# An adaLN block with attention and a mixture of experts: the router's work moved into the attention's loop

## The chip, the cores and the metric

The kernel runs on one core of one Trainium2 chip. The metric is the device time of one execution in microseconds (us). Engines: TensorE (PE), VectorE (DVE), ScalarE (ACT), GpSimd (POOL) and SyncE (SP), which here only issues DMAs.

## The reference

The input x is 16 batches of 256 tokens of 128 numbers. Everything is float32.

```
mod = silu(c) @ wmod                       # six rows per batch: sa, ca, ga, sb, cb, gb
h = layernorm(x) * (1 + ca) + sa
Q, K, V = h @ Wq + bq, h @ Wk + bk, h @ Wv + bv      # 16 heads of 8
scores = Q K^T / sqrt(8) + Q . rel_table[clip(j - i + 64, 0, 128)]
x = x + ga * (softmax(scores) V @ Wo + bo)
h = layernorm(x) * (1 + cb) + sb
logits = silu(h @ rw1 + rb1) @ rw2 + rb2             # rw1 128x512, rw2 512x8
k_logits, k_index = top_k(logits, 2);  k_prob = softmax(k_logits)
for e in range(8):                                   # h: 4096 tokens
    out += weight_of_e * (silu(h @ w1[e] + b1[e]) @ w2[e] + b2[e])
x = x + gb * out
```

## The kernel before

The program is a sequence of blocks. In a block each engine has its own queue of instructions, issued in order, and the engines meet by semaphores only; a new block starts when all engines are through the last.

**attention** (38 to 466 us of the trace) works in 16 batches of 8 steps, a step being two heads (`PAIRS = 8`). In a step (b, p) PE computes the products of Q with the table of relative positions for a later step (`distances`, tile psDist), the transposes of P of the step before (`turn`, psT), the scores of the next step (`scores`, psS), in every second step the product with V (`weigh`), and one "job" of the batch (`project`ions q01, q23, k01, k23, v, y, and the transposes nh and t, all in psM). DVE adds the bias to the scores and takes the maxima (`maxima`, L749), takes the job out of psM (`take`), and copies the distances to `stage` (`put_out`, L699). ACT does four exps (`exps`, L417) and copies the transposed P (`gather`, L428). The relative bias needs a shear: SyncE writes `stage` to a scratch in HBM with rows of 320 and reads it back with rows of 319 (`dist_d`, `written`, `bias_in`). Distances run AHEAD = 5 steps ahead of their maxima.

POOL splits Q and K into a high and a low part (`stack`, L332 and L334, four times a batch), normalises the batch after next (`normalise`, nrm), widens 1/l for the softmax (`widen`, linvD), and splits one piece of the expert weights a batch (`split_piece`, `pair`). The pieces are loaded and stored by SyncE:

```
for b in range(B):
    if b > 0:
        store_piece(b - 1)          # waits for pair_done
    load_piece(b)                   # waits for pair_done too
    for n in range(PAIRS):
        write(b, n)                 # stage -> scratch, waits for dist_out
        read(*before(b, n))         # scratch -> bias, waits for written
```

Since SyncE's queue is in order, `write(b, 0)` and the read of slot 7 of batch b-1 stand behind `store_piece(b - 1)`.

**route** (466 to 580 us): eight chunks of 512 tokens. DVE normalises and modulates, PE does the product with rw1 (psU), ACT the Silu, PE the product with rw2 and the transposes, DVE chooses the two experts and the slot of each token, and POOL scatters the tokens' rows to `slots_d`, the list of each expert (`dispatch`, 64 indirect DMAs of 128 rows). At its end DVE makes the table of the expert tiles, and SyncE fills up the ends of the lists (L936).

**experts** (580 to 758 us) runs the tiles of 384 rows, **combine** (to 790 us) weighs and adds. Neither is changed.

## Time and profile before

| | us |
|---|---|
| median of 3 runs | 789.81 (786.6 to 789.86) |
| the profiled execution | 791.67 |
| its span | 789.9 |
| attention's loop, first exp to last | 38.2 to 458.8 |
| last exp to the experts' first DMA | 458.8 to 579.8 |

| busy share of the span | PE | DVE | ACT | POOL |
|---|---|---|---|---|
| | 84% | 72% | 75% | 48% |

The time of a run lies 1.8 us over the span of its profile. PE's busy time is made of modelled ends of pipelined matmuls, so that a full PE is not one at its peak. SPq is SyncE's queue of DMAs; its numbers are the time to issue, the landing is told apart. "Idle before" is what an engine waited ahead of an instruction, and for whom.

### The profile page before, as it was taken

To read this page: it belongs to the slowest core of one execution; us is meant where nothing else is said; L and a number is where in the kernel's file an instruction comes from. 1 tells how busy PE (TensorE), PEld (TensorE's weight loads), DVE (VectorE), ACT (ScalarE), POOL (GpSimd) and SP (SyncE) were. 2 spreads that over 40 slices of the span, in tenths; PEclk is the share of its full clock that TensorE was granted. 3 is DMA by queue.
4 is the path that set the end of the run, shared out by engine and by line. 5 is a ranking of instruction groups with operands and counts; after the bars stand their busy time and mean duration, and the time that the engine had idled before them with its cause. 6 is when DMAs were issued, how large, how long until landed. Compare 5 with 4: busy or idle time off the path is not lost. (4 is left out here: it accounts for less than half of the span.)

```text
span 789.9 us, 16946 instructions
## 1 busy us (share of the span) xinstructions
PE 661.5 (84%) x4706; PEld 476.9 (60%) x4706; DVE 572.2 (72%) x2074; ACT 592.3 (75%) x1727; POOL 378.1 (48%) x388
## 2 busy tenths in 40 slices
PE   4589899999999999999999768997319999999500
PEld 3366566666666666666766534453318989999500
DVE  5998779989889899889998666764106656566337
ACT  2178889999999999999999955552108888888432
POOL 2544445465445554555445110777701555555614
PEclk9579989999999999999999989999559999999955
DMA  6859969989998889998989700111345888889256
GB/s 165 254 178 273 245 208 293 297 251 281 274 286 281 264 273 274 279 282 269 306 276 279 247 12 0 51 54 54 131 143 185 279 277 267 278 267 295 71 149 170
DMA packets 189426, 172.18 MB, mean 218 GB/s; under 512 B 18115, under 2 KB 175588, under 8 KB 189334
## 3 DMA queue, kind: packets, MB, share of 16 engines
q1 hardware_dynamic: 184070, 162.54, 67.3%
q0 software_dynamic: 4832, 8.44, 3.1%
q8 instruction: 38, 0.62, 0.4%
q14 instruction: 54, 0.44, 0.2%
q10 hardware_dynamic: 432, 0.14, 0.1%
HBM read 97.94 MB, written 74.63 MB: 218 GB/s over the span
## 5 line engine op out<-in xcount | busy, mean ns | idle before, releaser
L417 ACT ACTIVATE P<-NS,nmax 128x256 f32<-128x256 f32 x512 | 254.3, 505 | 17.5 <-DVE nmax L749 17.2
L749 DVE CUSTOM_DVE_ANT_0 NS<-psS,bias 128x256 f32<-128x256 f32 x512 | 186.0, 419 | 31.4 <-PE psS L532 22.3
L543 PE MATMUL psT<-ident,P 128*128 128x128 f32 x1024 | 143.3, 284 | 6.0 <-ACT PT L428 6.0
L428 ACT ACTIVATE PT<-psT 128x512 f32<-128x512 f32 x256 | 136.9, 587 | 6.6 <-PE psT L543 6.5
L1297 POOL DMA_INDIRECT results_d<-y,row_u x87 | 85.9, 987 | 92.0 <-ACT y L1316 73.7
L543 PEld LDWEIGHTS psT<-ident,P 128*128 128x128 f32 x1024 | 112.5, 144 | 20.4 <-ACT P L417 5.6
L699 DVE COPY stage<-psDist 128x768 f32<-128x768 f32 x126 | 118.8, 943 | 3.0 <-PE psDist L520 2.9
L417 ACT ACTIVATION_READ_ACCUMULATOR P<-NS,nmax 128x1 f32 x512 | 100.7, 197 | 0.0
L1414 DVE TENSOR_TENSOR FL<-F,FH 128x384 fp32r<-128x384 f32 x116 | 61.9, 554 | 51.5 <-ACT FH L1330 51.5
L1322 ACT ACTIVATE F<-psH,b1T 128x384 f32<-128x384 f32 x116 | 66.2, 583 | 21.7 <-PE psH L1373 21.2
L966 POOL DMA_INDIRECT slots_d<-rows,slot_u x64 | 61.6, 962 | 43.0 <-DVE slot_u L1152 23.8
L508 PE MATMUL psM<-hT,Wqk 128*128 128x256 f32 x248 | 72.1, 415 | 3.3 <-ACT yT L434 3.3
L532 PE MATMUL psS<-Kst,Qst 32*128 32x256 f32 x512 | 65.4, 333 | 11.1 <-DVE nmax L749 10.9
L332 POOL TENSOR_TENSOR part<-xqk,lowQ 128x512 fp32r<-128x512 f32 x32 | 33.3, 1040 | 84.1 <-DVE xqk L690 84.0
L555 PE MATMUL psO<-PT,V 128*32 128x256 f32 x1024 | 69.9, 391 | 0.7 <-ACT PT L428 0.7
L690 DVE TENSOR_SCALAR xqk<-psM,bqk 128x256 f32<-128x256 f32 x124 | 54.1, 478 | 19.0 <-PE psM L508 19.0
L332 POOL TENSOR_TENSOR part<-xqk,lowK 128x512 fp32r<-128x512 f32 x32 | 33.3, 1040 | 68.3 <-DVE xqk L690 68.1
L520 PE MATMUL psDist<-Tst,Qst 32*128 32x192 f32 x504 | 60.7, 319 | 1.5 <-DVE stage L699 1.5
L520 PEld LDWEIGHTS psDist<-Tst,Qst 32*128 32x128 f32 x504 | 38.7, 190 | 35.9 <-issue 31.7
L532 PEld LDWEIGHTS psS<-Kst,Qst 32*128 32x128 f32 x512 | 38.7, 186 | 33.7 <-issue 19.0
L1330 ACT ACTIVATE FH<-F 128x384 fp32r<-128x384 f32 x116 | 58.1, 532 | 0.0
L508 PEld LDWEIGHTS psM<-hT,Wqk 128*128 128x128 f32 x248 | 44.2, 198 | 19.4 <-issue 6.6
(222 smaller groups left out, 1188.6 us busy)
## 6 DMA issues: line engine op xcount, KB each, us to landing
dist_d<-stage SPq DMA_DIRECT2D x128, 384.0 KB, 4.1
bias<-dist_d SPq DMA_DIRECT2D x256, 192.0 KB, 3.3
wUp<-pairs_d SPq DMA_DIRECT2D x29, 512.0 KB, 4.5
wDown<-pairs_d SPq DMA_DIRECT2D x29, 512.0 KB, 5.0
pairs_d<-pair SPq DMA_DIRECT2D x16, 512.0 KB, 3.1
x<-slots_d SPq DMA_DIRECT2D x29, 193.5 KB
raw<-in_L_ffn_w_dram SPq DMA_DIRECT2D x16, 256.0 KB, 3.6
y<-results_d SPq DMA_DIRECT2D x16, 256.0 KB, 5.2
```

The costliest lines, as they stand in the source:

```text
L332: then(pool.tensor_tensor(part[:], xqk[:, i, :, :], rep(low[:], 1, 2).broadcast_to([128, 2, S]), ALU.mult))
L417: act.activation(P[:, p % 2, h, q, :], NS[:, p % 2, h, q, :], ACT.Exp, scale=-1.0, bias=nmax[:, p % 2, k:k + 1], accum_out=lsum[:, b % 2, ...
L428: act.activation(PT[:, (p // 2) % 2, 2 * (p % 2) + h, :], psT[:, h, :], ACT.Copy)\
L508: mm = pe.matmul(bank[:, S * n:S * n + S], w[:, 128 * g:128 * g + 128], hT[:], start=True, stop=True)
L520: mm = pe.matmul(bank[:, h, S * q:S * q + RW], Qst[at, par, g, 128 * q:128 * q + 128], Tst[at, q, :], start=True, stop=True)
L532: mm = pe.matmul(psS[:, h, S * q:S * q + S], Qst[at, par, g, 128 * q:128 * q + 128], Kst[at, par, g, :], start=True, stop=True)
L543: mm = pe.transpose(psT[:, h, S * k + 128 * q:S * k + 128 * q + 128], P[:, p % 2, h, q, 128 * k:128 * k + 128], ident[:])
L555: mm = pe.matmul(psO[32 * a:32 * a + 32, 0:S], V[:, par, k, g, a, :, :].rearrange("p c d -> p (c d)"), PT[:, g % 2, a, S * k:S * k + S], s ...
L699: dve.tensor_copy(stage[:, p, :, :, :], bank[:].rearrange("p h (q c) -> p h q c", q=2)[:, :, :, 0:RW])\
L749: dve.tensor_tensor_reduce(NS[:, p % 2, h, q, :], psS[:, h, S * q:S * q + S], bias[:, p, h, q, :], 1.0, 3e38, ALU.add, ALU.min, nmax[:, p ...
L1297: pool.indirect_dma_start(out=results_d, out_offset=bass.IndirectOffsetOnAxis(ap=row_u[:, j, k:k + 1], axis=0), in_=y[:, j % 2, k, :], in_ ...
L1322: act.activation(F[:, k, :], psH[:, k % 2, 0:ET], ACT.Silu, bias=b1T[:, bass.ds(e, 1), k:k + 1].rearrange("p a k -> p (a k)"))\
```

## The change

The block `route` goes; a short block `tables` is left of it. Each batch is routed inside the attention's loop, two to five batches after its attention, and the loop runs five further rounds (LAST = 5) in which only routing is left. Steps get a second job next to the one in psM, an "extra", in the unused columns of psDist (`spare`).

```diff
-AHEAD = 5
+AHEAD = 6
 SLOTS = 8
+STAGES = 4
+RINGS = 4
+LAST = 5
+M_SLOTS = ((("q23", 1),), (("k01", 1),), (("k23", 1),), (("logits", -3), ("v", 1)),
+           (("y", -1), ("nh", 2)), (("u01", -2),), (("u23", -2),), (("q01", 2),))
+X_SLOTS = ((), (), (), (("turn", -2),), (("back", -2),), (("rows", -3),), (("t", -1),), (("rank", -4),))
...
-        stage = t("stage", [128, SLOTS, 2, 2, RW])
+        stage = t("stage", [128, STAGES, 2, 2, RW])
...
+            def normalise_again(r):
+                at = slice(2 * r, 2 * r + 2)
+                pool.wait_ge(measured, 2 * r + 2)
+                past(pool, x_full, so_far(X_DONE, r + 1, 3)[0] if r > 0 else 0)
+                then(pool.tensor_scalar(var2[:], mv2[:, :, 1], EPS, None, ALU.add))
+                then(pool.tensor_tensor(rstd2[:], var2[:], power[:], ALU.pow))
...
+            def mix(r, half):
+                pool.wait_ge(squashed, 2 * r + half + 1)
+                at = slice(2 * half, 2 * half + 2)
+                pool.tensor_tensor(th[:, at, :], z[:, at, :], th[:, at, :], ALU.mult).then_inc(mix_done, 1)
...
+            for b in range(B + LAST):
+                live = b < B - 1
+                if 0 <= b - 4 < B:
+                    keys(b - 4, 0)
...
+                    stack(b + 1, (b + 1) % 2, 0)
+                if 0 <= b - 1 < B:
+                    widen(b - 1)
+                if 0 <= b - 3 < B:
+                    mix(b - 3, 1)
...
+                    stack(b + 1, (b + 1) % 2, 1)
+                if 0 <= b - 4 < B:
+                    knock_out(b - 4)
+                if 0 <= b - 2 < B:
+                    normalise_again(b - 2)
...
+                    stack(b + 1, (b + 1) % 2, 2)
...
                     normalise(b + 2)
-                split_piece(b)
-                for i in range(2):
-                    stack(b + 1, (b + 1) % 2, 2 + i, job_no(JOB_SLOTS[4 + i], b))
...
+                if 0 <= b - 4 < B:
+                    keys(b - 4, 1)
...
+                    stack(b + 1, (b + 1) % 2, 3)
+                if 0 <= b - 4 < B:
+                    count(b - 4)
+                if 0 <= b - 5 < B:
+                    send(b - 5)
+                if b < B:
+                    split_piece(b)
+                if 0 <= b - 2 < B:
+                    fill_rows(b - 2)
+                    mix(b - 2, 0)
...
+            def squash(r, half):
+                act.wait_ge(m_dve, so_far(M_DONE, r + 2, 5 + half)[1])
+                at = slice(2 * half, 2 * half + 2)
+                act.activation(th[:, at, :], z[:, at, :], ACT.Tanh, scale=0.5).then_inc(squashed, 1)
...
+                if p == 7 and 0 <= b - 2 < B:
+                    squash(b - 2, 0)
+                elif p == 0 and 0 <= b - 3 < B:
+                    squash(b - 3, 1)
...
+                elif name in ("u01", "u23"):
+                    at = slice(2 * ("u01", "u23").index(name), 2 * ("u01", "u23").index(name) + 2)
+                    i = dve.tensor_tensor(z[:, at, :], bank[:].rearrange("p (k s) -> p k s", k=2),
+                                          rep(rb1T[:, at], 2, S), ALU.add)
...
+            def put_out(n, bank):
+                p = n % PAIRS
                 dve.wait_ge(dist_done, n + 1)
-                past(dve, written[p], 16 * b)
+                if n >= STAGES:
+                    dve.wait_ge(written[(n - STAGES) % SLOTS], 16 * ((n - STAGES) // SLOTS) + 16)
...
+            def pick(r, n):
+                dve.wait_ge(keyed, 4 * r + n) if n else dve.wait_ge(x_dve, so_far(X_DONE, r + 3, 5)[1])
```

What the new names are. The router's first product comes in two jobs, u01 and u23, two blocks of 256 columns each. DVE takes them out of PSUM with rb1 added (z), ACT makes tanh(z/2) of 512 columns from SBUF, POOL multiplies it with z (`mix`), and the product with rw2, halved once, is done on z and on the product, so that silu(z) = (z + z tanh(z/2))/2. "turn" and "back" are the transposes to h2T and back to the rows that are sent; "rows" are the logits' transposes; `keys`, `knock_out` and `count` are the choice of the two experts on POOL, with `pick` on DVE for their maxima; "rank" is the product that counts the tokens ahead, and `send` the four scatters of a batch. The second layer norm has its variance from DVE (bn_stats) and its root from POOL, as a power of -0.5 with one Newton step. In PE's queue `distances` of a later step is now issued among the four products of `scores`, on the two row groups of 32 that these leave free.

POOL's queue around `pair`, in the middle of the loop. Before, this is the part from the second stack of Q to the last of K:

```order
L332 TENSOR_TENSOR part<-xqk,lowQ 128x512 [waits scores_done,stack_done,job_done]
L334 TENSOR_TENSOR Qst<-xqk,part 128x512 [waits pool_link]
L339 TENSOR_TENSOR nrm<-X,mv 128x256 [waits job_full]
L340 TENSOR_TENSOR nrm<-nrm,rstd 128x256 [waits pool_link]
L345 TENSOR_TENSOR pair<-raw,one 128x512 [waits pair_out,raw_in]
L347 TENSOR_TENSOR pair<-raw,pair 128x512 [waits pair_high]
L332 TENSOR_TENSOR part<-xqk,lowK 128x512 [waits scores_done,stack_done,job_done]
L334 TENSOR_TENSOR Kst<-xqk,part 128x512 [waits pool_link]
```

Of the change, from the last stack of K to the end of POOL's round (`chosen`, `both`, `earlier` are the choice of experts; 36224x129 is `slots_d`):

```order
L385 TENSOR_TENSOR Kst<-xqk,part 128x512 [waits pool_link]
L458 TENSOR_SCALAR chosen<-key,kmax 128x8 [waits picked]
L458 TENSOR_SCALAR chosen<-key,kmax 128x8
L469 TENSOR_TENSOR both<-chosen 128x16 [waits pool_link]
L470 TENSOR_TENSOR earlier<-earlier,both 128x8 [waits pool_link]
L471 TENSOR_TENSOR earlier<-earlier,both 128x8 [waits pool_link]
L486 DMA slots_d<-rows,slot_u 36224x129 [waits moved,slotted]
L486 DMA slots_d<-rows,slot_u 36224x129 x3
L396 TENSOR_TENSOR pair<-raw,one 128x512 [waits pair_out,raw_in]
L398 TENSOR_TENSOR pair<-raw,pair 128x512 [waits pair_high]
L476 COPY rows<-rows 128x2x128 [waits x_act]
L477 COPY rows<-token 128x2x2
```

`pair` stood ahead of the two stacks of K, and now stands behind all four stacks, the choice of experts and the four scatters. Behind it comes the product `th` of the first half, which waits for ACT's tanh.

DVE's queue in the step that puts out distances for slot 4 of the next batch. Before, with AHEAD = 5, this is step 7 (after the maxima of slot 7, the next step's follow):

```order
L749 ISA NS,nmax<-psS,bias 128x256
L749 ISA nmax 128x1
L699 COPY stage<-psDist 128x768 [waits written4,dist_done]
L749 ISA NS,nmax<-psS,bias 128x256 [waits exp_done,bias_in0,scores_done]
L749 ISA nmax 128x1
```

Of the change it is step 6:

```order
L996 ISA NS,nmax<-psS,bias 128x256
L996 ISA nmax 128x1
L909 TENSOR_TENSOR z<-psM,rb1T 128x512 [waits m_full]
L947 COPY stage<-psDist 128x768 [waits written0,dist_done,x_full]
```

The copy to `stage` waited for the write of the same slot a batch ago (written4), and now waits for the write four slots back (written0), which is that of slot 0 of the next batch.

SyncE's queue keeps its order. Before:

```order
L286 DMA pairs_d<-pair 128x1024 [waits pair_done]
L282 DMA raw<-in_L_ffn_w_dram 128x512 [waits pair_done]
L267 DMA dist_d<-stage 128x4x192 [waits bias_in0,dist_out]
L276 DMA bias<-dist_d 128x2x192 [waits max_done,written7]
L276 DMA bias<-dist_d 128x2x192
```

Of the change:

```order
L339 DMA pairs_d<-pair 128x1024 [waits pair_done]
L335 DMA raw<-in_L_ffn_w_dram 128x512 [waits pair_done]
L320 DMA dist_d<-stage 128x4x192 [waits bias_in0,dist_out]
L329 DMA bias<-dist_d 128x2x192 [waits max_done,written7]
L329 DMA bias<-dist_d 128x2x192
```

Nothing moved here but the engines around it.

## Rows read from the trace of the kernel before

**Rows 1.** A 35 us window: busy us (x instructions) of PE, PEld, DVE, ACT, POOL; clock; DMA
```profile
245.00:280.00 35.00, 34.54 (x302) 23.71 (x299) 31.55 (x118) 33.85 (x113) 18.02 (x17) 1.00 0.93 287
```

**Rows 2.** Instructions by line and form, 100 to 400 us: busy, mean ns, idle before
```profile
L417 ACT ACTIVATE P<-NS,nmax 128x256 f32<-128x256 f32 x368 | 182.7, 505 | 7.0 <-DVE nmax L749 6.8
L428 ACT ACTIVATE PT<-psT 128x512 f32<-128x512 f32 x186 | 99.4, 586 | 5.0 <-PE psT L543 4.9
L749 DVE CUSTOM_DVE_ANT_0 NS<-psS,bias 128x256 f32<-128x256 f32 x370 | 134.4, 419 | 17.2 <-PE psS L532 14.2 <-issue 0.9
L699 DVE COPY stage<-psDist 128x768 f32<-128x768 f32 x92 | 86.7, 942 | 2.0 <-PE psDist L520 2.0
L532 PE MATMUL psS<-Kst,Qst 32*128 32x256 f32 x372 | 46.9, 330 | 1.4 <-DVE nmax L749 1.4
L520 PE MATMUL psDist<-Tst,Qst 32*128 32x192 f32 x368 | 43.2, 312 | 0.0
```

**Rows 3.** POOL in order of time over one batch, 256 to 283 us: start, us, idle before
```profile
256.67 0.40 POOL L364 COPY linvD<-linv 128x256 f32<-128x256 f32 x1 [2.87 <-DVE linv L757]
260.09 1.04 POOL L332 TENSOR_TENSOR part<-xqk,lowQ 128x512 fp32r<-128x512 f32 x1 [3.02 <-DVE xqk L690]
261.21 1.28 POOL L334 TENSOR_TENSOR Qst<-xqk,part 128x512 fp32r<-128x512 f32 x1
266.22 0.61 POOL L339 TENSOR_TENSOR nrm<-X,mv 128x256 f32<-128x256 f32 x1
266.91 0.61 POOL L340 TENSOR_TENSOR nrm<-nrm,rstd 128x256 f32<-128x256 f32 x1
268.85 1.28 POOL L347 TENSOR_TENSOR pair<-raw,pair 128x512 fp32r<-128x512 f32 x1
282.23 0.40 POOL L364 COPY linvD<-linv 128x256 f32<-128x256 f32 x1 [2.87 <-DVE linv L757]
```

**Rows 4.** SyncE's DMA queue in order of time, same batch: start, us spent issuing
```profile
270.15 0.35 SPq L286 DMA_DIRECT2D pairs_d<-pair  x1
271.21 0.72 SPq L267 DMA_DIRECT2D dist_d<-stage  x1
272.03 1.61 SPq L276 DMA_DIRECT2D bias<-dist_d  x2
275.24 0.91 SPq L276 DMA_DIRECT2D bias<-dist_d  x2
```

**Rows 5.** Waits of SyncE's queue, 245 to 350 us: us in total, times, longest
```profile
SPq L286 <- POOL pair L347: 11.6, 4, 3.8
```

**Rows 6.** DMA issues of the page: count, KB each, us to landing
```profile
dist_d<-stage SPq DMA_DIRECT2D x128, 384.0 KB, 4.1
```

**Rows 7.** The shortest POOL instructions by line and form
```profile
L943 POOL MEMSET fill<- 128x3 f32 x1 | 0.2, 208 | 0.1
L948 POOL IOTA order<- 128x8 f32 x1 | 0.1, 130 | 0.0
```

**Rows 8.** POOL's first and last scatter, and the next block's first DMA, in order of time
```profile
492.78 1.19 POOL L966 DMA_INDIRECT slots_d<-rows,slot_u  x1 [23.78 <-DVE slot_u L1152]
572.60 0.95 POOL L966 DMA_INDIRECT slots_d<-rows,slot_u  x1 [0.30 <-issue]
...
579.82 1.49 SPq L1273 DMA_DIRECT2D wUp<-pairs_d  x2
```

**Rows 9.** End of the attention block and start of the next, in order of time
```profile
458.81 1.09 ACT L428 ACTIVATE PT<-psT 128x512 f32<-128x512 f32 x2
465.70 0.42 DVE L684 TENSOR_TENSOR X<-psM,X 128x256 f32<-128x256 f32 x1 [1.10 <-PE psM L503]
466.70 0.42 POOL L941 MEMSET fill<- 128x387 f32 x1 [6.41 <-POOLq L142]
```

**Rows 10.** The routing's table, in order of time
```profile
553.47 0.17 DVE L1197 CAST cnt_u<-cnt 128x8 uint32<-128x8 f32 x1
554.68 9.02 SPq L936 DMA_DIRECT2D slots_d<-fill  x8
```

More of the change, by code:

```diff
@@ new lines, in send @@
+            def send(r):
+                pool.wait_ge(slotted, r + 1)
+                pool.wait_ge(moved, r + 1)
+                for j in range(2):
+                    for k in range(2):
+                        n = 2 * r + k
+                        pool.indirect_dma_start(
+                            out=slots_d,
+                            out_offset=bass.IndirectOffsetOnAxis(ap=slot_u[:, j, n:n + 1], axis=0),
+                            in_=rows[:, j, r % RINGS, k, :], in_offset=None).then_inc(sent[r % RINGS], 16)
@@ L737, in _ @@
             dve.wait_ge(bias_zero, 2)
[L738 to L739 removed]
+            first("v", 5, 0, psO)
+            first("nh", 6, 1, psM)
             def maxima(b, p):
@@ L775, in step @@
             def step(b, p):
[L776 to L786 removed]
+                route_r, mean_r = b - 4, b - 1
@@ new lines, in step @@
+                routed, meant = 0 <= route_r < B, 0 <= mean_r < B
+                if b < B:
+                    maxima(b, p)
+                if routed and p in (0, 4):
+                    pick(route_r, 0 if p == 0 else 3)
+                if meant and p == 7:
+                    moments_again(mean_r)
+                if 0 <= b - 5 < B and p == 0:
+                    slots(b - 5, 0)
+                if (b, p) == (0, 0):
+                    first("q01", START, 1, psO)
+                at = before(b, p)
@@ new lines, in step @@
+                for name, of in M_OF.get(at, ()):
+                    if name not in BY_ACT:
+                        dve.wait_ge(m_full, M_DONE[at][0] + 1)
+                        take(name, of, psM, int(name == "v")).then_inc(m_dve, 1)
+                if p == 0 and 0 < b <= B:
+                    inverses(b - 1)
+                if meant and p == 7:
+                    variance(mean_r)
+                if 0 <= b - 5 < B and p == 1:
+                    slots(b - 5, 1)
+                n = PAIRS * b + p + AHEAD
@@ new lines, in step @@
+                if n < STEPS:
+                    past(dve, x_full, so_far(X_DONE, b, p)[0])
+                    put_out(n, psD)
+                if p == 2 and 0 < b <= B:
+                    context(b - 1)
+                for name, of in X_OF.get((b, p), ()):
+                    if name not in BY_ACT:
+                        dve.wait_ge(x_full, X_DONE[b, p][0] + 1)
+                        take_extra(name, of)
+                if routed and p in (1, 2):
+                    pick(route_r, p)
@@ L857, in mixture, with tables @@
         combine(nc, X, results_d, p1, p2, gbB, y_sent, out_v)
-def route(nc, X, ident, modT, mv, rstd, rw1_s, rb1T, rw2_s, rb2T, slots_d,
-          p2, gbB, firstrow, expert, rows, slot_u, fill, sent, filled):
+def tables(nc, ident, modT, v1, v2, earlier, ones, slots_d, p2, gbB, firstrow, expert, fill, filled):
     with ExitStack() as ctx:
@@ L1062, in _ @@
-            turn(0, 0)
-            for c in range(3):
-                step(c, c % 2)
-            with pe.Fori(1, CHUNKS // 2 - 1) as m:
-                step(2 * m + 1, 1)
-                step(2 * m + 2, 0)
-            step(CHUNKS - 1, 1, last=True)
-            turn_logits(CHUNKS - 1)
-            rank(CHUNKS - 1, 1)
-            pe.wait_ge(slotted, CHUNKS)
-            pe.matmul(psR[:, 0:EXP], ones[:], earlier[:, 1, CK, :], start=True, stop=True)\
-                .then_inc(counted, 1)
+            pe.wait_ge(totalled, 1)
@@ L1076, in _ @@
+            pe.matmul(psR[:, 0:EXP], ones[:], total[:], start=True, stop=True).then_inc(counted, 1)
             pe.transpose(psL[0:B, 0:E], modT[:, 5, :], ident[:]).then_inc(gate2, 1)
```

690 lines of the change are left out of this document (331 added, 359 removed).

## Prediction

> **What bounds the kernel now.** I read the windows first, then the groups by form, then POOL and SyncE's queue in order of time, since the change moves work to POOL and leaves SyncE's order alone. In the attention loop (38 to 459 us) ACT is busy 33.9 of 35 us, PE's records fill 34.5, DVE has 31.6 and POOL only 18.0 [rows 1]. A batch takes 25.56 us: that is the distance between two copies to linvD [rows 3]. ACT sets it: a step's four exps start 0.49 us apart and hold it 1.97 us, its two copies of P 0.95 us, against a step of 3.2 us. Behind ACT there is a chain that the busy shares don't show. SyncE's queue issues in order, and once a batch its store of the expert weights' piece (L286) waits for POOL's `pair`: 11.6 us in four waits [rows 5]. In the batch shown `pair` ends at 268.85 + 1.28 = 270.13 and the store is issued at 270.15 [rows 3, 4]. Behind that store stand the scratch write of slot 0 of the next batch and, behind the write, the bias read of slot 7 of this one. Now this hurts nobody, since POOL is done by mid-batch.
>
> After the loop come 121.0 us from the last exp (458.8) to the expert block's first DMA (579.8) [rows 8, 9]. The routing's first scatter starts at 492.78, and 63 more follow 1.267 us apart: POOL's scatters end that stage, not the router's arithmetic.
>
> **The change, part by part.** *What goes.* The 121.0 us are taken out, and something shorter comes back (below).
>
> *What DVE, ACT and PE get per batch in the loop.* ACT: two tanh of 512 columns and one copy of 256. No row has a tanh; the copy of 512 out of PSUM takes 586 ns [rows 2]. Bounds are 0.4 and 0.7 us each, I take 0.5, with the copy 1.3 us. DVE: two adds of 512 columns out of PSUM (two thirds of the 942 ns of the 768-column copy, 0.6 us each), h2T and logitT (0.4 each), four maxima, statistics and slots of 0.1 to 0.2 each: 3.7 us. PE: four products with rw1 and a few transposes, 4 us, less what distances gain by being issued among the scores. Distances and scores are 43.2 and 46.9 us for 92 and 93 steps, 0.47 and 0.50 us a step [rows 2]; run side by side they would give back up to 0.4 us a step, run one after the other nothing. With these alone a batch would be 26 to 27.5 us, since idle time of some 1 us a batch stands on each engine. I count none of it in the forecast, as it lies under the wait below, which is longer.
>
> *What POOL gets.* Today: four times a part and its difference (1.12 to the second's start, some 1.24 for it, 2.36 us each, 9.44), two halves of nrm (1.26 with the gap), the two `pair` (267.5 to 270.13, 2.65), linvD (0.40): 13.8 us [rows 3]. New, in the order of its code: two products `th` of 512 columns (1.28 each as `pair`, 2.56), n2 (1.26 as nrm), the copy of rows (0.5), four scatters (4 x 1.267 = 5.07 [rows 8]) and 21 instructions on 2 to 16 elements: keys 3 twice, knock_out 4, the rsqrt by `pow` and one Newton step 6, count 5. Their price no row shows. The nearest are 130 ns (an iota of 8) and 208 ns (a memset of 3) [rows 7], and two chained ones stand 0.08 us apart beyond their time [rows 3]. Bounds 0.10 and 0.40 us (linvD's copy of 256 elements); I take 0.17 + 0.07 = 0.24, 5.0 us in all. POOL's work is then 28.2 us a batch, more than the batch is now.
>
> The Trainium skill (GPSIMD Engine Reference, Engine selection) says not to put elementwise work on GpSimd where VectorE can do it, as two-input work is about half as fast. Its 2.6 cycles an element would make 512 columns 1.11 us, an estimate by that page; this trace shows 1.04 and 1.28. By the page `th` would cost 0.34 us a batch less, and the row decides.
>
> *Where it comes to lie: the term that decides.* `split_piece(b)`, which makes `pair`, was ahead of the last two stacks; now it stands behind all four, behind count(b-4) and behind the scatters. SyncE's order has not moved. DVE now puts the distances of slot 0 of batch b+1 out in step 2 of batch b, and from there SyncE stands at the store, with write and read queued behind it. The stage buffer has 4 slots, not 8, so DVE's put_out in step 6 waits for that very write (`written0`), and the maxima of step 7 wait for the bias read behind it. Call D the end of `pair` and S the end of ACT's first tanh in step 7, for which POOL waits.
> From D to S: store, load and issue of the write take 1.1 us (270.13 to 271.21 [rows 4]), landing 4.1 [rows 6] (the row says 4.0: the next read that needs it comes at 275.24). Then DVE: stage 0.87, t 0.33, the first of the maxima 0.5; ACT: four exps 1.97, two copies 0.95, tanh 0.55. That is 5.2 + 5.2 = 10.4 us, in which POOL has 0.5 us of work.
> From S to D': th 1.28, keys 0.72, stack 2.36, linvD 0.40, th 1.28, stack 2.36, knock_out 0.96, the rsqrt's six 1.44, n2 1.26, stack 2.36, nrm 1.26, keys 0.72, stack 2.36, count 1.20, scatters 5.07, pair 2.65: 27.7 us. What these wait for comes in time: q01 by 2.1 us, q23 by 5.3, the maximum behind knock_out by 10.
> A full batch is 38.1 us, 12.5 longer. Is DVE at step 6 by then? At 6 x 3.2 + 2.2 = 21.4 us after the batch's start it is, and two waits on its way (for keys in step 4, for n2 in step 3) cost 4 us: 25.5, still before D + 5.2 = 33.
>
> *Sum over the loop.* The scatters run from batch 5, so 5 to 13 are full: 9 x 12.5 = 112.5. Batch 14 has no nrm: 11.2. Batch 4 has no scatters: 7.4. Batch 3 has no keys and count: POOL then waits for q and k as now, D is at 20.1, the batch 30.0, 4.4. Batch 2: D at 19.2, 3.5. Batches 0, 1 and 15 together 1. Sum **+140 us**.
>
> *The tail.* After the last exp: copies and tanh 1.5, then POOL: th 1.3; five th 6.4; scatters of batches 11 to 15, 25.3; n2 and rsqrt twice 5.4; keys, knock_out, count four times 14.4; copies 1.6; and 3 to 4 us of waits for DVE's maxima between them. So it ends some 59.4 us on. From the last scatter's end to the next block's first work are 6.3 us (573.55 to 579.82 [rows 8]); a change of block without scatters is 0.6 (466.12 to 466.70 [rows 9]). The tables, which used to lie under the scatters, now stand alone: 1.2 for the total and its product, and from the counts at 553.47 to the end of the eight fills at 554.68 + 9.02 another 10.2 us [rows 10]. Together 59.4 + 6.3 + 1.2 + 10.2 + 0.6 = 77.7 instead of 121.0: **-43 us**. Experts and combine are as before.
>
> Profiled execution: 791.67 + 140 - 43 = 888.7 us (its span is 789.9). The median before is 789.81, 1.9 less: 886.8, so **887 us**.
>
> **Rivals.** *A, the wait closes no loop.* If SyncE's store doesn't bite, POOL's own 28.2 us a batch or the other engines' 27 set the pace: 2.6 more in ten batches and 1 in three, +29; 791.67 + 29 - 43 - 1.9 = **776 us**, faster. It decides at D: the write must have landed by step 6, so `pair` must end by 21.4 - 5.2 = 16.2 us of a batch, and 27.7 us of POOL stand ahead of it. For it speaks only that the wait costs nothing now; against it, 2.9 us a batch of waiting there already. 5%.
> The Trainium skill (TensorEngine Tiling, Key Properties) has different row tiles run in parallel; distances and scores would then overlap fully. If instead they did not, PE's work would be some 29 us a batch, and A would come to 790 rather than 776; the forecast, with PE waiting anyway, stays.
> *B, POOL is dearer.* Small instructions at 0.40 us: 21 x 0.16 = 3.4 us in 11 batches and 13 in the tail, +50, **937 us**. Nearly the same comes out if an instruction behind scatters first waits for them, up to the 5.3 us more that the block's change takes beyond the 0.6 without scatters: 10 x 5.3 + 4 x 5 = 73, 960. Nothing in the trace has POOL compute behind a scatter in one block. 22%.
> *C, POOL is cheaper.* Small ones at 0.10 us, 2.9 less a batch, and the write lands 1 us sooner on an idle queue: 10 x 3.9 + 10 in the tail, **838 us**. 18%.
> *D, the two terms cancel* (790 within 0.5%): the loop would have to grow by 4.3 us a batch in ten, between A and C, for which no row speaks. 2%.
> The forecast has 53%.
>
> **How the numbers follow.** 887 is the likeliest case's. The range that leaves 2 in 10 out takes in C and B without its dearest end: **838 to 945 us**. About 0.5% is what a measurement here can tell from no change. Faster is A, 0.05; same is D, 0.02; slower 0.93.
>
> **What would show it.** SyncE's waits for `pair` grow from 2.9 to 15 us or more a batch; DVE's wait for a DMA ahead of `stage` in step 6, some 8 us a batch, where there was none; POOL's wait for tanh ahead of `th`, some 10 us; linvD copies 38 us apart from batch 5 on, 29 to 33 before; ACT busy two thirds in the loop; some 59 us from the last exp to POOL's last scatter, with small POOL instructions at 0.17 us. Wrong would be: linvD copies 28 us apart (A), or a gap behind every fourth scatter (B).

## The result, and the profile after

The changed kernel takes 955.83 us (951.21 to 958.91), the kernel before in the same session 792.26 us: a ratio of 1.208 (95% interval 1.205 to 1.212). The forecast was 887 us with a range of 838 to 945. The direction and the mechanism came out, the size didn't: the profiled execution is 67 us over the sum.

The loop over SyncE's store is there, as [rows 3 to 5] let one expect. The queue's and the engines' waits between 240 and 500 us (some six batches; us in total, times, longest):

```profile
SPq L339 <- POOL pair L398: 122.3, 6, 20.8
ACT P L570 <- DVE nmax L996: 77.8, 24, 10.7
POOL th L444 <- ACT th L596: 64.8, 6, 11.3
DVE stage L947 <- DMA dist_d<-stage: 58.3, 6, 10.0
```

SyncE waits 20 us a batch for `pair`, where it waited 2.9; DVE 9.7 us for the scratch write, where there was no such wait; POOL 10.8 us for the tanh, ahead of `th`. ACT, which was busy 33.9 of 35 us [rows 1], has 27.0 of 42.7 us in this batch, and PE's mean granted clock is 0.84 (columns as in rows 1):

```profile
400.70:443.40 42.70, 28.84 (x255) 20.23 (x253) 26.41 (x103) 27.04 (x86) 26.86 (x45) 0.84 0.57 174
```

One turn of the loop, in POOL's order of time, from the end of one `pair` (D) over the tanh (S) to the next `pair` (D'); it answers to [rows 3]:

```profile
409.22 1.26 POOL L398 TENSOR_TENSOR pair<-raw,pair 128x512 fp32r<-128x512 f32 x1
...
421.60 1.27 POOL L444 TENSOR_TENSOR th<-z,th 128x512 f32<-128x512 f32 x1 [10.64 <-ACT th L596]
423.36 0.60 POOL L450 TENSOR_SCALAR key<-logit,v 128x8 f32<-128x8 f32 x2 [0.49 <-DVE v L1020]
424.04 0.22 POOL L453 TENSOR_TENSOR key<-key,order 128x16 f32<-128x16 f32 x1
425.57 1.04 POOL L383 TENSOR_TENSOR part<-xqk,lowQ 128x512 fp32r<-128x512 f32 x1 [1.31 <-DVE xqk L918]
...
433.48 0.23 POOL L432 TENSOR_SCALAR var<-mv 128x2 f32<-128x2 f32 x1
433.80 0.72 POOL L433 TENSOR_TENSOR rstd<-var,power 128x2 f32<-128x2 f32 x1
434.60 0.20 POOL L434 TENSOR_TENSOR tmp<-rstd 128x2 f32<-128x2 f32 x1
...
449.81 0.96 POOL L486 DMA_INDIRECT slots_d<-rows,slot_u  x1 [0.30 <-issue]
450.79 1.27 POOL L396 TENSOR_TENSOR pair<-raw,one 128x512 fp32r<-128x512 f32 x1
452.14 1.26 POOL L398 TENSOR_TENSOR pair<-raw,pair 128x512 fp32r<-128x512 f32 x1
```

And what happens between D and S, in SyncE's queue, DVE and ACT (rows of three timelines; before, [rows 4] had the same order of DMAs with nobody behind them):

```profile
410.51 0.35 SPq L339 DMA_DIRECT2D pairs_d<-pair  x1
411.43 0.73 SPq L320 DMA_DIRECT2D dist_d<-stage  x1
...
415.50 0.96 DVE L947 COPY stage<-psDist 128x768 f32<-128x768 f32 x1 [9.49 <-DMA dist_d<-stage]
417.43 0.42 DVE L996 CUSTOM_DVE_ANT_0 NS<-psS,bias 128x256 f32<-128x256 f32 x1 [0.65 <-issue]
...
420.90 0.62 ACT L596 ACTIVATE th<-z 128x512 f32<-128x512 f32 x1
```

D is at 410.48. The write is issued 0.95 us later, DVE copies at 415.50 (forecast 415.7), the tanh runs at 420.90, POOL goes on at 421.60: 11.1 us. From S to D' at 453.40 it is 31.8 us. Together 42.9, where the forecast had 10.4 + 27.7 = 38.1.

What the forecast didn't have at all is in the clock. The same stretch in pieces of 4 us (the last three columns are the granted clock, the DMA share and GB/s):

```profile
408.00:412.00 4.00, 0.72 (x7) 0.42 (x4) 0.00 (x0) 0.00 (x0) 2.88 (x4) 1.00 0.22 83
412.00:416.00 4.00, 0.00 (x0) 0.00 (x0) 0.51 (x1) 0.00 (x0) 0.00 (x0) 0.52 1.01 295
416.00:420.00 4.00, 1.05 (x10) 0.83 (x10) 3.35 (x15) 2.04 (x9) 0.00 (x0) 0.50 1.06 334
420.00:424.00 4.00, 4.00 (x24) 2.43 (x24) 2.64 (x13) 3.26 (x11) 1.87 (x3) 0.50 1.01 317
424.00:428.00 4.00, 4.00 (x28) 3.35 (x27) 2.44 (x7) 2.05 (x5) 2.57 (x4) 0.77 1.00 298
428.00:432.00 4.00, 3.41 (x39) 2.30 (x38) 4.00 (x18) 3.79 (x13) 3.58 (x4) 1.00 0.92 282
```

PE stands still for 10.2 us, waiting for the late maxima; the granted clock falls to 0.50 (1.2 of 2.4 GHz) and stays there until 424 to 428, while PE already works again. PE's groups on either side of that point (start, us of the group):

```profile
420.64 1.94 PE L782 MATMUL psO<-PT,V 128*32 128x256 f32 x16
422.51 2.08 PE L690 MATMUL psM<-hT,Wqk 128*128 128x256 f32 x4
424.38 1.74 PE L767 MATMUL psT<-ident,P 128*128 128x128 f32 x8
...
426.48 1.13 PE L690 MATMUL psM<-hT,Wqk 128*128 128x256 f32 x4
427.45 1.04 PE L767 MATMUL psT<-ident,P 128*128 128x128 f32 x8
429.51 1.07 PE L782 MATMUL psO<-PT,V 128*32 128x256 f32 x16
```

Three groups take 5.8 us instead of 3.2, 2.5 more. The projection at 422.51 is q01, for which POOL's `part` waits at 425.57: so the idle time of one wait comes back as a longer step in the other half of the loop. The turns before and behind this one look the same: the clock is at 0.50 in some pieces of 4 us at 328 to 340, 372 to 380 and 460 to 464. The Trainium skill (TensorE: Matmul & The Clock Gate, Part 1) knows just these two levels, half rate when the engine has been idle and full rate when it has been busy; the rows agree, with 1.94 and 1.07 us for the same sixteen matmuls.

The tail, with the end of attention and the experts' first weights (before: [rows 8 to 10]):

```profile
724.09 0.96 POOL L486 DMA_INDIRECT slots_d<-rows,slot_u  x1 [0.30 <-issue]
730.62 0.42 POOL L1199 IOTA steps<- 128x88 f32 x1 [5.58 <-POOLq L167]
...
733.24 8.44 SPq L1194 DMA_DIRECT2D slots_d<-fill  x8
743.06 1.49 SPq L1324 DMA_DIRECT2D wUp<-pairs_d  x2
```

The last exp ends at 660.0. To the last scatter's end it is 65.1 us (forecast 59.4), from there to the first weights 18.0 (18.3).

### The profile page after: what moved, and what is told of

Read it like the earlier page. It is cut to its first block and busy times, and to the rows that moved or that the text cites. A ratio compares the mean times of both kernels' runs of the same rounds, so it can differ in the third digit from the quotient of the medians.

```text
span 954.1 us, 18251 instructions
## 1 busy us (share of the span) xinstructions
PE 640.6 (67%) x4994; PEld 480.3 (50%) x4994; DVE 573.3 (60%) x2030; ACT 581.7 (61%) x1714; POOL 535.7 (56%) x821
## 5 line engine op out<-in xcount | busy, mean ns | idle before, releaser
L749 PE MATMUL psS<-Kst,Qst 32*128 32x256 f32 x512 | 69.4, 351 | 153.1 <-DVE nmax L996 152.9
L767 PEld LDWEIGHTS psT<-ident,P 128*128 128x128 f32 x1024 | 123.8, 148 | 30.0 <-issue 14.5
L749 PEld LDWEIGHTS psS<-Kst,Qst 32*128 32x128 f32 x512 | 41.7, 201 | 180.7 <-DVE nmax L996 170.0
L444 POOL TENSOR_TENSOR th<-z,th 128x512 f32<-128x512 f32 x32 | 40.7, 1273 | 144.7 <-ACT th L596 144.7
L570 ACT ACTIVATION_READ_ACCUMULATOR P<-NS,nmax 128x1 f32 x512 | 96.7, 189 | 0.0
L690 PE MATMUL psM<-hT,Wqk 128*128 128x256 f32 x244 | 82.9, 471 | 1.5 <-DVE xqk L918 1.4
L782 PE MATMUL psO<-PT,V 128*32 128x256 f32 x1024 | 80.0, 437 | 0.8 <-ACT PT L581 0.8
L486 POOL DMA_INDIRECT slots_d<-rows,slot_u x64 | 63.9, 998 | 22.9 <-issue 22.9
L690 PEld LDWEIGHTS psM<-hT,Wqk 128*128 128x128 f32 x244 | 50.4, 229 | 23.1 <-issue 11.0
L1423 PE MATMUL psH<-xH,wUp 128*128 128x384 f32 x116 | 43.9, 378 | 4.4 <-DVE xL L1459 2.4
```

The source lines that it names most:

```text
L486: pool.indirect_dma_start(out=slots_d, out_offset=bass.IndirectOffsetOnAxis(ap=slot_u[:, j, n:n + 1], axis=0), in_=rows[:, j, r % RINGS, k ...
L570: act.activation(P[:, p % 2, h, q, :], NS[:, p % 2, h, q, :], ACT.Exp, scale=-1.0, bias=nmax[:, p % 2, k:k + 1], accum_out=lsum[:, b % 2, ...
L690: mm = pe.matmul(bank[:, S * n:S * n + S], w[:, 128 * g:128 * g + 128], hT[:], start=True, stop=True)
L749: mm = pe.matmul(psS[:, h, S * q:S * q + S], Qst[at, b % 2, g, 128 * q:128 * q + 128], Kst[at, b % 2, g, :], start=True, stop=True)
L767: mm = pe.transpose(psT[:, h, S * k + 128 * q:S * k + 128 * q + 128], P[:, p % 2, h, q, 128 * k:128 * k + 128], ident[:])
L782: mm = pe.matmul(psO[32 * a:32 * a + 32, 0:S], V[:, par, k, g, a, :, :].rearrange("p c d -> p (c d)"), PT[:, g % 2, a, S * k:S * k + S], s ...
```

## The experiments

Each run is compared with the kernel before, run beside it on the same chip (788 to 792 us). "Batch" is the mean distance of two linvD copies in mid-loop; in e1, e5 and e6 single batches differ by 1 to 4 us. "kmax" is the maximum of the second choice, which DVE takes for POOL; an "extra" is PE's second job of a step.

| run | median us | ratio to before, 95% | batch us |
|---|---|---|---|
| the changed kernel | 955.8 | 1.205 to 1.212 | 42.8 |
| e1 pair behind the first stack | 872.0 | 1.099 to 1.111 | 34.9 |
| e2 SyncE's store late | 823.9 | 1.037 to 1.049 | 31.3 |
| e3 8 stages | 958.1 | 1.208 to 1.222 | 42.9 |
| e4 1.35 us more on POOL | 980.8 | 1.235 to 1.251 | 44.2 |
| e5 kernel before, pair late | 1022.2 | 1.290 to 1.305 | 41.9 |
| e6 pair behind n2 | 865.7 | 1.092 to 1.106 | 35.0 |
| e8 e2, n2 first | 824.9 | 1.040 to 1.053 | 31.5 |
| e9 e8, less on POOL | 831.1 | 1.049 to 1.062 | 32.1 |
| e10 e2, kmax in step 5 | 822.3 | 1.031 to 1.042 | 30.6 |
| e11 e6, kmax in step 5 | 825.7 | 1.035 to 1.046 | 30.7 |
| e12 e9, kmax in step 5 | 821.6 | 1.031 to 1.042 | 30.8 |
| e13 loads a batch later | 958.4 | 1.208 to 1.216 | 42.9 |
| e14 e12, distances apart | 819.2 | 1.032 to 1.040 | 30.8 |
| e15 e12, first maximum early | 819.2 | 1.032 to 1.040 | 30.8 |
| e16 e14 and e15 | 819.8 | 1.033 to 1.040 | 30.8 |
| e17 e16, extra first | 810.4 | 1.022 to 1.030 | 30.2 |
| e18 e17, mix on POOL | 819.6 | 1.034 to 1.044 | 30.3 to 31.9 |
| e19 e17, distances merged | 812.2 | 1.022 to 1.035 | 30.2 |

### Is it the loop over SyncE's store? (e1, e2, e3, e5, e4)

e1 moves one line of POOL's round:

```
                     stack(b + 1, (b + 1) % 2, 0)
+                if b < B:
+                    split_piece(b)
...
                     send(b - 5)
-                if b < B:
-                    split_piece(b)
```

> The changed kernel, with split_piece(b) moved from behind the scatters to behind POOL's first stack of the round; the same instructions otherwise. Theory (the loop of waits: pair late, SyncE's store in order ahead of the scratch write and the bias read, stage and maxima late, tanh late, POOL late): pair is then ready some 6 us into a batch, SyncE's waits for pair (265 us) all but vanish, and POOL's own work is left, some 30 to 31 us a batch instead of 42.8. That is 10 x 12 for the full batches, 11.6 for the first and some 15 for batches 2 to 4: about 808 us, 795 to 840. Rival 1 (POOL's work or a slower TensorE clock sets the batch, wherever pair stands): 935 to 956. Rival 2 (another wait takes the place of this one at once, so that only part is given back): between, with a batch of 35 us or more: 860 to 900.

e2 leaves POOL alone and moves SyncE's two DMAs:

```
             for b in range(B):
-                if b > 0:
-                    store_piece(b - 1)
-                load_piece(b)
+                if b == 0:
+                    load_piece(b)
                 for n in range(PAIRS):
                     write(b, n)
...
                         read(*before(b, n))
+                    if b > 0 and n == 6:
+                        store_piece(b - 1)
+                        load_piece(b)
```

> The changed kernel with POOL's order left as it is, and SyncE's store of the piece and load of the next one moved in its queue from ahead of write and read 0 to behind write and read 6 of the section. Theory: it is the place in SyncE's queue relative to pair that costs, so this gives the same as moving pair: about 810 us, 795 to 845, a full batch of 30 to 32 us. Rival 1 (POOL's late pair costs by itself, by what stands on POOL behind it): 935 to 956. Rival 2 (the load of the next piece comes late and POOL waits for raw): 850 to 900 with a wait of POOL for raw.

e2 gives 823.9 us and a batch of 31.3 us, as the theory said within 2%: 132 of the 164 us that the change costs hang on the place of two DMAs in a queue, with not one instruction less. POOL's wait for the tanh is 1.3 us a batch instead of 10.8. The granted clock is 1.00 in every piece of 4 us from 240 to 400 us. So e2 also shows the half of the loop from `th` on at full clock. Scores start 2.65 us ahead of `th` there as in the changed kernel (280.12 and 282.77, against 418.95 and 421.60), but POOL waits for nothing behind `th`:

```profile
282.77 1.28 POOL L446 TENSOR_TENSOR th<-z,th 128x512 f32<-128x512 f32 x1 [1.33 <-ACT th L598]
...
284.89 1.04 POOL L385 TENSOR_TENSOR part<-xqk,lowQ 128x512 fp32r<-128x512 f32 x1
```

`part` follows `th` 2.12 us later, in the changed kernel 3.97.

e1 takes SyncE's wait away as well, but gives only 872: rival 2, another wait. Its POOL still waits 5 us for the tanh, and PE waits for POOL in two places, neither of which was there in the changed kernel at that size (240 to 500 us):

```profile
POOL th L444 <- ACT th L596: 35.9, 7, 6.1
PE psO L791 <- POOL linvD L425: 13.4, 8, 1.7
PE psDist L698 <- POOL n L439: 11.4, 8, 1.4
```

e3 changes `STAGES = 4` to `STAGES = 8`:

> The changed kernel with STAGES = 8 instead of 4, so that DVE's copy to stage in step 6 waits for no write of this batch. Theory: the bias read of slot 7 stands behind the same store, so the maxima of step 7 wait instead, until 6 to 7 us behind the end of pair; a full batch gets at most 1 us shorter: 940 to 956 us. Rival (halving the stages is the cause): the 9.5 us of waiting ahead of the copy go, and the batch is 33 to 35 us: 845 to 870.

958.1 us and a batch of 42.9, 2 us above the range expected and far from the rival's 845 to 870: the halved stages are not the cause. DVE's wait ahead of the copy is gone, and the same time stands ahead of the maxima, which need the bias read behind the same store (the trace gives that wait as issue):

```profile
DVE NS L996 <- issue: 66.1, 7, 9.7
POOL th L444 <- ACT th L596: 65.3, 6, 11.2
```

e5 makes the loop in the kernel before, without any of the new work:

```
                 normalise(b + 2)
-                split_piece(b)
                 for i in range(2):
                     stack(b + 1, (b + 1) % 2, 2 + i, job_no(JOB_SLOTS[4 + i], b))
+                split_piece(b)
```

> The kernel before with one line moved: split_piece(b) behind the last two stacks of K instead of ahead of them. No work is added. Theory: pair then ends about 24 us into a batch, behind k23 of step 6, the bias of slot 7 comes 7 us later, and the loop from there over seven steps, the stack and pair closes at some 33 to 35 us a batch instead of 25.6: 15 x 8.5 = 125 us, about 915 us, 880 to 945. Rival (POOL's added work is what counts, and its order is worth nothing while it has 7 us of idle time a batch): within 5 us of before.

1022 us, nearly twice the cost expected, and more than the whole change. POOL is busy a third of the time there. So the loop needs nothing but the place of `pair`. `pair` ends at 356.6, the maxima of step 7 follow at 363.6 as worked out. What was not worked out is the clock: it is at 0.50 until 372.

```profile
356.00:360.00 4.00, 0.00 (x0) 0.00 (x0) 0.00 (x0) 0.00 (x0) 0.56 (x1) 0.52 0.64 209
360.00:364.00 4.00, 0.00 (x0) 0.00 (x0) 0.45 (x3) 0.00 (x0) 0.00 (x0) 0.50 1.04 327
364.00:368.00 4.00, 2.93 (x22) 1.38 (x22) 3.35 (x15) 3.92 (x14) 0.00 (x0) 0.50 1.03 310
368.00:372.00 4.00, 4.00 (x19) 2.99 (x18) 1.95 (x4) 2.74 (x9) 0.40 (x1) 0.50 0.90 255
372.00:376.00 4.00, 4.00 (x36) 2.62 (x35) 3.49 (x14) 3.24 (x11) 1.42 (x2) 0.85 0.90 279
```

How much of the 7 us or more beyond the forecast batch is the clock, no run separates.

e4 makes the first instruction of `split_piece` twice:

```
+                then(pool.tensor_tensor(pair[:, 0, :], raw[:], one[:], ALU.mult))
                 pool.tensor_tensor(pair[:, 0, :], raw[:], one[:], ALU.mult).then_inc(pair_high, 1)
```

> The changed kernel with the first instruction of split_piece made twice, one chained behind the other: 1.27 + 0.08 = 1.35 us more of POOL's work a batch, ahead of the end of pair. Theory: that work lies in the loop of waits, so each batch gets 1.35 us longer although POOL stands idle for 10.6 us in each: 16 x 1.35 = 22, about 977 us, 970 to 984. Rival (a batch is set elsewhere and POOL's idle time takes it up): 951 to 959.

980.8 us, a batch of 44.2: 1.35 us more of POOL's work makes each batch 1.4 us longer, though POOL stands idle a quarter of it. That is what a loop means.

### A second link when `pair` comes early (e6, e8, e10, e11)

e6 puts `split_piece(b)` behind `normalise_again(b - 2)`; e8 is e2 with POOL's round in another order (`mix`, `normalise_again`, `knock_out`, second stack). Both test n2 as the link of a second loop.

> The changed kernel with split_piece(b) moved from behind the scatters to behind normalise_again, SyncE's order untouched. From the two runs before: with pair behind POOL's first stack a batch took 34.7 us, and with SyncE's store moved instead 31.3. Theory: in both the loop from the first tanh over th, stack and linvD to n2 (13.1 us), and from n2 over PE's transposes in step 3 to the tanh of step 7 (17.5 us and 0.7) decides, and pair ahead of n2 lies in it with its 2.6 us. Behind n2 it lies in neither loop: it ends about 16 us behind the tanh, and with 11.1 from there to the next one that loop is 27. A full batch of 31.3 us, about 828 us, 818 to 845. Rival 1 (the early pair cost by SyncE's queue, or the store's transfer): 31.3 not reached, 34 to 35 us a batch, 865 to 880. Rival 2 (n2 isn't in it and SyncE's store still bites): 33 us or more, above 845.

> The kernel with SyncE's store late (824 us, 31.3 us a batch), with POOL's round put in the order widen, mix, normalise_again, knock_out, second stack, instead of widen, mix, second stack, knock_out, normalise_again. No instruction is added. Theory: n2 comes 3.6 us earlier, its loop falls to 27.7 us, and POOL's own sum, 31.3 less the 1.3 us in which it waits for the tanh, sets the batch: 30.0 us, 824 - 13 x 1.3 = about 807 us, 798 to 816. Rival (31.3 us is what the other engines make of a batch, n2 is not the link): 820 to 828.

Both missed. e8 gains nothing from an n2 that is 3.6 us earlier, so n2 is not what sets e2's 31.3 us. e6 stays at 35.0 us a batch with n2 free of `pair`; its waits between 240 and 500 us name another link:

```profile
DVE kmax L1020 <- POOL key L453: 30.0, 8, 3.8
PE psM L671 <- DVE V L905: 28.2, 8, 3.5
ACT rows L605 <- issue: 29.4, 8, 3.7
```

DVE takes the maximum of the second choice in step 4, and V's copy out of psM, the copy to `stage` and the next step's maxima are queued behind it. POOL's keys for it stand behind all of the round so far, `pair` included. e10 (on e2) and e11 (on e6) change one number, which puts it a step later:

```
-                if routed and p in (0, 4):
+                if routed and p in (0, 5):
```

> The changed kernel with split_piece(b) behind normalise_again (866 us, 34.8 us a batch) and kmax taken in step 5; SyncE's order as in the changed kernel. Theory: with pair ahead of them the keys came 3.8 us late for step 4; in step 5 they are late by 0.5 us at most, the first loop (SyncE's store) is at 27 us, and the batch is 30 to 31 us: 866 - 13 x 4.3 = 810 us, 798 to 828. Rival (SyncE's store still bites, or the transfer of the pieces): above 850.

> The kernel with SyncE's store late (824 us, 31.3 us a batch), with one number changed: DVE takes the maximum kmax of the second choice in step 5 instead of step 4. In the two runs before DVE waited there, 1.2 to 3.8 us a batch, for POOL's keys, and PE's v, ACT's rows and all later steps with it; that waiting grew just where the batch did. Theory: the link that closes the second loop is this one, POOL's keys(b-4, 1) to DVE's step 4, not n2. In step 5 it waits for nothing, and the batch is left with the sum of POOL's work, 30.0 us: 824 - 13 x 1.3 = 807 us, 798 to 815. Rival (31.3 us comes from the steps themselves, the wait is only their slack): 820 to 828.

e11: 35.0 to 30.7 us a batch, as the theory said. The median falls by 40 us, 865.7 to 825.7, about what some ten batches of 4.3 make; the 810 expected came from counting thirteen. e10: 31.3 to 30.6 a batch, but the tail grew by 4.5 us and took most of it back. Its 822.3 lies in the rival's range. So what held e6 back was POOL's keys to DVE's step 4.

e11 has SyncE's queue in the old order, and SyncE still waits for `pair` there (240 to 500 us), 6.6 us in each of nine batches:

```profile
SPq L339 <- POOL pair L398: 59.3, 9, 7.1
```

Yet its batch is as short as e10's, where SyncE never waits for `pair`. It is not the wait in the queue that costs, but that the write and the read behind it come too late.

What holds e1 at a batch of the same length as e6's stays open. The link of e6 shows in e1 only with 1.0 us a batch (DVE's wait for the keys), no more than in e2 (1.2). In e1 `pair` stands ahead of linvD and n2, for which PE waits as shown above, and in e6 it stands behind both: e6 may have traded one link for another. No run puts kmax in step 5 with `pair` where e1 has it. Part of the time of both is again the clock: it falls to between 0.50 and 0.95 for 8 to 12 us in the batches looked at (e1 at 320 to 328, e6 at 352 to 364).

### What is left at 31 us a batch (e9, e12, e14 to e19)

The forecast had 26 to 27.5 us a batch for DVE, ACT and PE, and 28.2 for POOL, in the case without the loop. e9 is e8 with the high part of `pair` made by ACT (a copy in step 4) and the `th` product of the first half made by DVE (step 0 of the next batch). e12 is e9 with kmax in step 5.

> The kernel of the third of these runs, with two pieces taken off POOL: the th product of the first half goes to DVE (step 0 of the batch after), and the high part of pair is rounded by ACT (step 4). POOL has 30.0 - 1.28 - 1.35 = 27.4 us a batch then, DVE 27.2 + 0.7, ACT 26.7 + 0.6. Theory (POOL's sum sets the batch in the run before, and behind it come DVE and ACT at some 28 with their stalls): 28.5 us a batch, about 787 us, 775 to 798, the same as the kernel before or a little faster. Rival (the merged steps are bound by the chain over PE, DVE and ACT at 30 us): 800 to 815.

> The kernel with two pieces taken off POOL (831 us, 32.0 us a batch) and kmax taken in step 5. There POOL waited 4.2 us a batch for DVE's maximum of step 0, and DVE 1.7 us for the keys in step 4: a loop that POOL's shorter sum didn't touch. Theory: in step 5 that loop gets a step of 3.3 us shorter, and the batch is 28.5 us (DVE 27.9, POOL 27.4, ACT 27.3): 831 - 14 x 3.4 = 783 us, 774 to 797, the kernel before or a little less. Rival (DVE's own order with its extra product is the bound at 30 us): 800 to 815.

831.1 and 821.6 us, both above the ranges of theory and rival: 2.2 us less busy time on POOL a batch (26.95 in e10, 24.75 in e12), with 0.4 and 0.5 us more on DVE and ACT, brings nothing (e12 also has e8's order of POOL's round, which by itself gained nothing). POOL's sum isn't the bound behind the loops. e14, e15 and e16 try the other suspects: PE's merged issue (`distances(...)` ahead of `scores(...)`), and DVE's maximum of step 0, for which POOL waited in e12:

```
-                if routed and p in (0, 5):
-                    pick(route_r, 0 if p == 0 else 3)
+                if routed and p == 5:
+                    pick(route_r, 3)
+                if 0 <= b - 3 < B and p == 6:
+                    pick(b - 3, 0)
```

> The kernel with less work on POOL and kmax in step 5 (822 us, 30.8 us a batch), with the distances of a step issued on their own ahead of scores, not among them. Side by side the two take about 0.6 us a step, one after the other 0.47 + 0.50. Theory 1 (PE's order is no part of the bound, DVE and ACT stand at 88% and wait for maxima and scores): up to 3 us a batch more PE work of which half is seen, 822 to 845 us. Theory 2 (the merged burst waits for DVE's copy to stage as well as for the maxima, and binds PE and DVE to each other): 1 to 2 us a batch less, 795 to 808 us.

> The same kernel (822 us, 30.8 us a batch), with DVE's first maximum of the logits taken in step 6 of the batch before instead of step 0; the logits are there from step 5. POOL waited 2.9 us a batch for it. Theory: this is the third loop, from that maximum over POOL's keys, stack, linvD, th and n2 to PE's step 3, and over five steps back to step 0; without it POOL starts its round some 3 us earlier and the batch is what DVE and ACT need with their stalls, 29 us: 822 - 10 x 1.8 = 804 us, 794 to 812. Rival (the steps themselves take 30.8 us, POOL's wait is slack): 818 to 825.

> The last two edits together: the first maximum in step 6, and distances on their own ahead of scores. If the third loop was the bound (theory of e15), PE's order may decide behind it: with theory 1 of e14 this is 5 to 20 us slower than e15, with theory 2 it is 10 us faster, about 794 us.

All three at 30.8 us a batch and 819 to 820 us: neither theory of e14 came out, and of e15 the rival did. POOL's wait only moved to the next thing that it needs (in e15 DVE's `xqk`, 2.8 us, instead of the first maximum, 2.9). In e16's timeline of DVE one batch (340.34 to 371.09) holds six waits of 3.2 us in all, and work for the rest; most of the waits are for PE's extra product in the step, which stands behind the scores in PE's queue:

```profile
342.40 0.96 DVE L958 COPY stage<-psDist 128x768 f32<-128x768 f32 x1 [0.99 <-PE psDist L712]
358.65 0.17 DVE L1031 TENSOR_REDUCE v<-logit 128x2 f32<-128x16 f32 x1 [0.44 <-POOL logit L465]
365.42 0.96 DVE L958 COPY stage<-psDist 128x768 f32<-128x768 f32 x1 [0.49 <-PE psDist L708]
368.71 0.96 DVE L958 COPY stage<-psDist 128x768 f32<-128x768 f32 x1 [0.89 <-PE psDist L716]
```

e17 issues the extra ahead of the scores, e18 gives `th` back to POOL, e19 is e17 with the distances among the scores again.

> The kernel with both edits (820 us, 30.8 us a batch), with PE's extra product of a step issued ahead of the scores instead of behind them. DVE's copy to stage waits for it: 0.99, 0.49 and 0.89 us in steps 6, 4 and 5. Theory (DVE is the floor: 27.4 us of work and 3.4 of waits): the extra runs under DVE's maxima, 2 to 2.5 us of waits go, a batch of 28.5 us, 820 - 10 x 2.3 - 3 = about 794 us, 788 to 804. Rival (something else holds 30.8 us, the waits are its slack; or scores, now behind the extra, come late by as much): 815 to 825.

> The same, with the th product of the first half back on POOL: DVE 0.68 us less, POOL 1.28 us more (26.3). Theory (DVE is the floor): 0.7 us a batch less than e17, about 787 us, 780 to 798. Rival (POOL's loops close again behind it): the same as e17 or up to 10 us more.

> The last but one kernel (810 us, 30.2 us a batch), with the distances issued among the scores again, the extra product still ahead of both. PE has 25.7 us of work a batch then instead of 28.4. Theory 1 (PE at 94% is what is left): a batch of 29 us or less, 792 to 803 us. Theory 2 (the three engines wait for each other within every step, and with distances behind the maxima DVE's copy to stage waits again, as it did for the extra): 30 to 31 us, 808 to 822 us.

e17 gives 810.4 us: the best of all, 0.6 us a batch less and shorter first and last batches (from the first exp to the last 477.7 us instead of 488.5), but not the 2.3 us a batch expected. The tail is no shorter, 82.0 us for 81.4. Its window of 100 us:

```profile
sum 100.00, PE 93.92 PEld 67.44 DVE 89.39 ACT 90.03 POOL 82.11; mean PE 93.92 PEld 67.44 DVE 89.39 ACT 90.03 POOL 82.11
```

e18 frees DVE of 1.0 us a batch (26.4 instead of 27.4) and is slower by 9 us. Most of its batches take 30.3 us, as e17's, but some 31.9, and POOL's wait for the tanh is back (up to 1.9 us); its tail is 2 us longer. e19 frees PE of 2.8 us a batch and gains nothing. So PE's work alone is not the floor. For DVE's the evidence is weaker, since e18 gave POOL more work at the same time. That DVE, ACT and PE, at some 90% each, hold each other up by handing every step on is how these runs look; it was argued, not shown. Which order of hand-overs would go below 30 us stays open.

e13 moves the six loads of the router's weights back to section 1 (and the halving of rw2 a batch on), for the first batch:

```
-                if b == 0:
+                if b == 1:
                     sp.wait_ge(pads_zero, 2)
```

> The changed kernel with the six small loads of the router's and the experts' weights and biases (5.5 us of SyncE's queue) issued behind section 1 of its queue, as before, instead of behind section 0, and the halving of rw2 a batch later. Theory 1 (they are issued at 50 to 56 us, while SyncE would wait for pair until 62.4 anyway): no difference, 951 to 959 us. Theory 2 (their issue or their many small packets delay the first batch, whose end came 11.6 us later than before): 941 to 947 us.

958.4 us, theory 1: the loads are not it. The first linvD copy is at 81.2 in the changed kernel, 69.5 before and 79.6 in e13. Here too SyncE waited for `pair`, until 62.5 where it was 56.0; in e2, without that wait, the copy is at 75.1, so up to 6 us are the wait. The other 5.6 stay open. They are hard to read, since the granted clock from 39 to 60 us differs from kernel to kernel: 0.76 and then 0.83 in the kernel before, 0.66 and 0.81 in the changed one, 1.00 and 0.66 in e13 (39 to 50 us and 50 to 60 us).

## Why the prediction was wrong

**What bounds the kernel now, and the term that decides**: right. The store, the write behind it, DVE in step 6, the tanh, `th`: each wait was named and is there. "The write must have landed by step 6" is the condition; e2 meets it, and gets back 132 us. That it isn't the number of stages, and that it needs none of the new work, e3 and e5 show.

**D to S, 10.4 us**: 11.1. The write, the copies, maxima and exps were right; 0.65 us of issue ahead of the maxima was not in it, and the tanh took 0.62 us and not 0.55.

**S to D', 27.7 us**: 31.8, the step that failed. Three parts of the 4.1:
- "What these wait for comes in time: q01 by 2.1 us": POOL waited 0.49 us for a maximum of DVE and 1.31 and 0.34 us for q, 2.1 us in all. PE made q01 at a clock of 0.50, in 2.08 us instead of 1.13, behind sixteen matmuls that took 1.94 instead of 1.07. In e2, at full clock and with the same distance from scores to `th`, none of the three waits is there. So the forecast left out what the wait does to the clock, and the clock to the steps behind it.
- Small POOL instructions, 21 at 0.24: the six of the square root take 2.2 us instead of 1.44 (`pow` alone 0.72), the keys 0.90 and 0.87 instead of 0.72 each, `knock_out` 1.22 instead of 0.96, `count` 1.46 instead of 1.20. 1.6 us. The bounds of 0.10 to 0.40 held for all but `pow`.
- The first scatter waits 0.53 us to issue: 0.4 us.

**Case B's second half**, an instruction behind scatters that waits for them: it doesn't. `pair` starts at 450.79 behind the last scatter's 449.81 + 0.96. The 5.6 us of waiting come at the change of block.

**Sum over the loop, +140 us**: +200. Nine full batches at 42.8 instead of 38.1 are 42 us; batches 2, 3, 4 and 14 another 9, of the same causes; batch 0 and 1, for which "1" stood, cost 11. SyncE's queue waits for `pair` in batch 0 too (6.7 us), and that was not looked at; the rest of the 11 stays open.

**The tail, -43 us**: 83.1 us stand where 77.7 were forecast. The change of block and the tables were right (18.0 for 18.3); the 59.4 of POOL's work became 65.1. With the durations from the loop, two square roots with n2 are 1.6 us more than forecast, four choices of experts 3.4, and the issue ahead of five groups of scatters 2.0: a little more than the 5.7 missing. POOL waits only 4.9 us for others in it.

**Rival A, 776 us**: its condition did not hold, and its price was wrong too. With the loop gone (e2) the kernel is at 824, not 776, since a batch is 31.3 us there, and 30.2 in the best variant, not 25.6 + 2.6. The sum of an engine's work was nearly right (DVE 23.0 of [rows 1] and 3.7 make 26.7, 27.2 measured in e2; ACT 24.7 and 1.3 make 26.0, measured 26.7). Wrong was to let the busiest engine's sum be the batch: in e2 4 to 5 us of a batch stay idle on each engine. As far as these kernels show, the change is slower than before even without the wait: the best of them stands at 1.026.

Distances and scores do run side by side: in the changed kernel they start at 418.96 and 418.95, and issued one after the other (e17) they cost PE 28.4 us a batch instead of 25.7 (e19). In time it made no difference, so the 790 us that the prediction named for the other case found no support; by its own numbers (29 us a batch instead of 28.2, in 13 batches) it would have been 786.

**The range** to 945 ended 11 us short. It took the two dear cases one at a time, and left the dearest end of one out; what the clock would do to PE in a loop with 10 us of idle time in it was in no case. The forecast had the right mechanism and direction; the size failed in S to D' above all.

## What to carry to other kernels

When work is moved so that a wait closes a loop, price the loop at the clock that its own idle time leaves: 10 us without TensorE work cost 2.5 us more in the three groups behind, and POOL 2.1 us of waiting, in the turn shown. Before placing work on an engine, list what stands behind each of its products in the other queues; a store and a load in order ahead of time-critical DMAs cost 132 us here, and moving them took no extra instruction. And don't take the busiest engine's sum for the length of a step that passes through three engines: here 27.2 to 28.4 us of work a batch never took less than 30.2.

## What the runs showed of the hardware

- `pow` on 128x2 takes 0.72 us on POOL, with 8 instances between 240 and 580 us at a mean of 722 ns; a multiplication of the same shape takes 0.20. A comparison with a scalar per partition (128x8) takes 0.31, 0.22 is the price of a product of 128x16.
- POOL computes right behind its scatters (450.79, with the last scatter's row ending at 450.77); at the change of block it stood 5.58 us behind the last one (725.05 to 730.62).
- TensorE ran at 1.2 GHz on to about 426 us in the changed kernel, though its first matmuls behind the wait were at 418.95; the four turns between 320 and 470 us show the same fall to 0.50.
- DVE's cast of four slots (128x4 to uint32) took 0.16 us in some batches of the changed kernel and 0.52 in others, 0.65 in e16, and 1.14 to 1.18 in each batch looked at of e2, e10 and e11; why, no run shows.
